# RWKV-style recurrence on one core: scores in column tiles of 64 tokens with r placed per head

## The chip, the cores and the metric

The kernel runs on one core of one Trainium2 chip. The metric is the device time of one execution in microseconds (us). Before the change it was 3697.69 us, the median of three runs between 3695.16 and 3704.74.

## The reference

One layer: `x = x + attention(layernorm(x))`, then `x = x + ffn(layernorm(x))`, for 4096 tokens of 1024 channels in float32. The part that the change touches is the recurrence of the attention, with 16 heads of 64 channels:

```
w = exp(-exp(dd))                       # decay per token and channel
def step(S, (r_t, k_t, v_t, w_t)):      # S: one 64x64 state per head
    kv    = k_t[..., :, None] * v_t[..., None, :]
    out_t = einsum('bhn,bhnm->bhm', r_t, u * kv + S)
    return kv + w_t[..., :, None] * S, out_t
out = scan(step, 0, (r, k, v, w))       # over 4096 tokens
out = (out - mean) * rsqrt(var + EPS)   # per head
out = (out * ln_gamma + ln_beta) * g
return einsum('bta,ca->btc', out, W_o)
```

The other phases (token mixing, the projections to r, k, v and g, and the ffn with a sum of eight factor matrices) stay as they are.

## The kernel before

The program has four phases with a barrier of all engines between them: front, streams, recurrence, ffn. TensorE does the matmuls (each is a load of the stationary operand and a matmul proper), VectorE, ScalarE and GpSimd the elementwise work, SyncE starts the transfers. Each engine runs its own list of instructions in order, and waits on semaphores where it needs another's result.

The recurrence phase (`recurrence_phase`) cuts the 4096 tokens into 32 chunks of 128. Chunks 0 to 5 and 30 to 35 (the last four only drain the pipeline) are written out, and chunks 6 to 29 are a loop whose pass holds two chunks (`steps`, `eng.Fori`). One call of `body(i, ...)` on each engine does parts of up to five chunks: the levels of chunk i, keys, outputs and state of i - 1, norm and gate of i - 2, and the projection with W_o of i - 3 and i - 4.

Within a chunk the scores (r of token t against k of an earlier token s, with the decays between them) are built in seven levels. At level l the tokens are blocks of 2^l; a right block's r meets the k of its left neighbour. Between levels VectorE multiplies the right blocks of r by the decay of their left neighbour (`scale_r`), and GpSimd multiplies the left blocks of k by the decay of the right one (`scale_k`), so level l + 1 waits for both. On TensorE (`level`) levels 0 to 4 are 64 small matmuls each: for 8 channel blocks b, 2 heads j in a block (64 rows each) and 4 token quarters q, a stationary tile of 32 tokens of k and 16 moving columns of r. Level 5 is 32 matmuls of 32 tokens by 32 columns, level 6 is 16 matmuls of 64 by 64. In float32 each of them is issued as two loads and two matmuls; transposes and the f32r matmuls of the projection are issued as one of each.

The results go to PSUM in two pairs of banks used in turn (`pair_of`, `LEVEL_USE`). VectorE takes what is valid out of them with a mask into `near` (`copy_level`, levels 0 to 4; `copy_diagonal` adds the bonus term u), ScalarE spreads `near` into the score matrix `at` (`spread_near`) and copies levels 5 and 6 there directly (`copy_fifth`, `copy_sixth`). `outputs` multiplies r by the state and `at` by v; `state_part` makes the chunk's new state from the transposed keys (`turn_keys`, `copy_keys`); `turn_norm`, `scale_norm`, `gate`, `y_high` and `y_low` prepare the projection, whose 48 matmuls of 512 columns (`project`) TensorE does in seven blocks between the levels (`SECOND`, `FIRST`).

## Time and profile before

| | |
|---|---|
| median of three runs | 3697.69 us |
| the profiled execution | 3710.23 us, span 3708.4 us |
| granted TensorE clock, mean | 0.91 |
| busy, of the span | TensorE 3262.0 us (88%), its loads 2479.4 (67%), VectorE 1869.6 (50%), ScalarE 1022.5 (28%), GpSimd 1072.9 (29%) |
| instructions | 98838, of them 41312 matmuls and 41312 loads |

In the page's row of the span in 40 slices the recurrence is slices 22 to 35. A digit is the busy share of a slice in tenths, PEclk the clock that TensorE was granted in tenths of full speed (half is 1.2 GHz, full is 2.4 GHz):

```profile
PE   6999599999999999889995788878778888859999
PEclk9998599999999999999996688888888888979999
```

A group of rows of a time line merges instructions of one kind that follow each other: start, duration, engine (PE is TensorE, DVE is VectorE, ACT is ScalarE, POOL is GpSimd), the line of the program, the tiles out<-in, the count after x, and in brackets the idle time ahead of the first and what ended it. "Issue" means that the profile shows nothing that the engine waited for.

### The profile page before, as it was taken

To read this page: it belongs to the slowest core of one execution; us is meant where nothing else is said; L and a number is where in the kernel's file an instruction comes from. 1 tells how busy PE (TensorE), PEld (TensorE's weight loads), DVE (VectorE), ACT (ScalarE), POOL (GpSimd) and SP (SyncE) were. 2 spreads that over 40 slices of the span, in tenths; PEclk is the share of its full clock that TensorE was granted. 3 is DMA by queue.
4 is the path that set the end of the run, shared out by engine and by line. 5 is a ranking of instruction groups with operands and counts; after the bars stand their busy time and mean duration, and the time that the engine had idled before them with its cause. 6 is when DMAs were issued, how large, how long until landed. Compare 5 with 4: busy or idle time off the path is not lost. (4 is left out here: it accounts for less than half of the span.)

```text
span 3708.4 us, 98838 instructions
## 1 busy us (share of the span) xinstructions
PE 3262.0 (88%) x41312; PEld 2479.4 (67%) x41312; DVE 1869.6 (50%) x2545; ACT 1022.5 (28%) x1845; POOL 1072.9 (29%) x685
## 2 busy tenths in 40 slices
PE   6999599999999999889995788878778888859999
PEld 2222278888888888668884666666666666748887
DVE  6764354565456555454433655555555555533332
ACT  3553322222223222222211323223223223322221
POOL 1110143344433443233322323323223323202121
PEclk9998599999999999999996688888888888979999
DMA  6543453353335333333313333323333333232221
GB/s 198 166 142 101 124 166 123 120 169 126 125 121 171 123 122 123 115 120 122 120 68 94 115 94 95 107 89 100 91 92 96 100 94 98 83 114 85 85 90 68
DMA packets 332956, 422.28 MB, mean 114 GB/s; under 512 B 32792, under 2 KB 198040, under 8 KB 332600
## 3 DMA queue, kind: packets, MB, share of 16 engines
q1 hardware_dynamic: 332600, 416.80, 35.7%
q8 instruction: 313, 5.13, 0.6%
q14 instruction: 43, 0.35, 0.0%
HBM read 270.43 MB, written 144.71 MB: 112 GB/s over the span
## 5 line engine op out<-in xcount | busy, mean ns | idle before, releaser
L694 POOL TENSOR_TENSOR p_xx<-p_h 128x512 f32<-128x512 f32 x256 | 392.3, 1533 | 1042.0 <-DVE p_prod L746 872.4
L855 PE MATMUL p_out<-p_hi,p_whi 128*128 128x512 f32 x1536 | 604.2, 393 | 5.3 <-DVE p_wlo L733 5.3
L855 PE MATMUL p_out<-p_lo,p_whi 128*128 128x512 f32 x1536 | 605.0, 394 | 0.0
L855 PE MATMUL p_out<-p_hi,p_wlo 128*128 128x512 f32 x1536 | 604.2, 393 | 0.0
L1097 POOL TENSOR_TENSOR r_kb<-r_kb,r_decays 128x512 f32<-128x512 f32 x192 | 312.7, 1629 | 723.4 <-PE r_a L1433 586.8
L746 DVE SCALAR_TENSOR_TENSOR p_prod<-p_mix,p_maa,p_xx 128x512 f32<-128x512 f32 x256 | 192.1, 750 | 631.7 <-issue 463.3
L1433 PE MATMUL r_a<-r_rb,r_kb 64*32 64x16 f32 x20480 | 229.9, 197 | 197.5 <-issue 158.2
L1433 PEld LDWEIGHTS r_a<-r_rb,r_kb 64*32 64x32 f32 x20480 | 205.0, 116 | 296.5 <-issue 295.8
L1146 DVE TENSOR_TENSOR r_rb<-r_rb,r_decays 128x512 f32<-128x512 f32 x192 | 133.7, 696 | 490.1 <-PE r_a L1433 444.1
L807 ACT ACTIVATE p_stage<-p_out 128x512 f32<-128x512 f32 x256 | 153.1, 598 | 777.7 <-PE p_out L855 777.7
L738 DVE TENSOR_TENSOR p_lo<-p_xf,p_hi 128x512 fp32r<-128x512 f32 x256 | 365.0, 1434 | 0.2
L855 PEld LDWEIGHTS p_out<-p_hi,p_whi 128*128 128x128 f32 x1536 | 291.6, 190 | 69.3 <-issue 5.8
L855 PEld LDWEIGHTS p_out<-p_hi,p_wlo 128*128 128x128 f32 x1536 | 291.5, 190 | 64.6
L855 PEld LDWEIGHTS p_out<-p_lo,p_whi 128*128 128x128 f32 x1536 | 291.6, 190 | 62.8
L799 ACT CAST p_hi<-p_xf 128x512 fp32r<-128x512 f32 x256 | 158.9, 621 | 325.9 <-DVE p_xf L751 325.9
L1527 PE MATMUL r_w<-r_wohi,r_yhi 128*128 128x512 f32 x512 | 228.2, 446 | 4.8 <-DVE r_xb L1228 4.7
L1527 PE MATMUL r_w<-r_wolo,r_yhi 128*128 128x512 f32 x512 | 207.5, 405 | 25.1 <-issue 25.1
L1527 PE MATMUL r_w<-r_wohi,r_ylo 128*128 128x512 f32 x512 | 214.5, 419 | 0.0
L855 PE MATMUL p_out<-p_whi,p_hi 128*128 128x512 f32 x512 | 201.5, 393 | 14.1 <-DVE p_lo L738 14.0
L1792 PE MATMUL o_f<-o_wfhi,o_hhi 128*128 128x512 f32 x512 | 205.8, 402 | 0.0
L1794 PE MATMUL o_f<-o_wfhi,o_hlo 128*128 128x512 f32 x512 | 203.0, 396 | 0.0
L1793 PE MATMUL o_f<-o_wflo,o_hhi 128*128 128x512 f32 x512 | 202.9, 396 | 0.0
(136 smaller groups left out, 5156.8 us busy)
## 6 DMA issues: line engine op xcount, KB each, us to landing
p_h<-hT SPq DMA_DIRECT2D x256, 256.5 KB, 2.9
p_factor<-in_factors SPq DMA_DIRECT2D x128, 256.0 KB, 2.8
n_x<-in_hidden SPq DMA_DIRECT2D x32, 512.0 KB, 6.1
hT<-n_h SPq DMA_DIRECT2D x64, 256.0 KB, 2.9
wT<-n_stage SPq DMA_DIRECT2D x64, 256.0 KB, 2.1
kT<-p_stage SPq DMA_DIRECT2D x64, 256.0 KB, 2.1
rT<-p_stage SPq DMA_DIRECT2D x64, 256.0 KB, 2.1
gT<-p_stage SPq DMA_DIRECT2D x64, 256.0 KB, 2.1
```

Of the source, the lines that this page charges most:

```text
L694: pool.tensor_tensor(xx[:, b % 2, :], h[:, b, 0:WIN], h[:, b, 1:WIN + 1], ALU.subtract).then_inc(xx_ready.sem, 1)
L738: dve.tensor_tensor(lo[:, parity, b, :], xf[:, b % 2, :], hi[:, parity, b, :].bitcast(F32), ALU.subtract).then_inc(lo_ready.sem, 1)
L746: dve.scalar_tensor_tensor(prod[:, b % 2, :], ps_mix[b % 2][:], maas[:, s, b:b + 1], xx[:, b % 2, :], ALU.add, ALU.mult).then_inc(prod_rea ...
L799: act.copy(hi[:, parity, b, :], xf[:, b % 2, :]).then_inc(hi_ready.sem, 1)
L807: act.activation(stage[:, b % 4, :], ps_out[b % 4][:], function).then_inc(copied.sem, 1)
L855: mm = pe.matmul(ps_out[n % 4][:], left, right, start=b == 0 and xs is hi and ws is w_hi, stop=b == CB - 1 and xs is lo)
L1097: pool.tensor_tensor(left, left, by(right_decay, left.shape), ALU.mult).then_inc(k_done.sem, 1)
L1433: mm = pe.matmul(bank[QUAD * q:QUAD * q + QUAD, j, HEAD * b:HEAD * b + QUAD // 2], kb[rows, parity, b, QUAD * q:QUAD * q + QUAD], right[ro ...
L1527: mm = pe.matmul(ps_w[:], left[:, own, b, :], right[:, b, cols], start=n == 0, stop=n == 3 * CB - 1)
L1792: pe.matmul(ps_f[g][:], h_hi[:, parity, b, :], wf_hi[:, b, cols], start=b == 0, stop=False)
L1793: pe.matmul(ps_f[g][:], h_hi[:, parity, b, :], wf_lo[:, b, cols], start=False, stop=False)
L1794: mm = pe.matmul(ps_f[g][:], h_lo[:, parity, b, :], wf_hi[:, b, cols], start=False, stop=b == CB - 1)
```

## The change

The scores of two heads are computed by one matmul over all 128 rows. For that the right blocks of r are copied at each level into a tile `rbd` in which the first head's rows hold its r in columns 0 to 63 and zeros in 64 to 127, and the second head's the other way round (`place_r` on ScalarE, two copies of 64 partitions by 512 elements a level, in two buffers used in turn). `scale_r` waits for the placing in place of the matmuls. Levels 0 to 5 all become 16 matmuls of a stationary tile of 64 tokens by 64 moving columns (32 for each head), level 6 becomes 8 matmuls of 64 tokens by 128 columns. `near`, its masks and the masked copies are twice as wide, and there are six such copies in place of five; `copy_fifth` is gone, and `spread_near` makes two copies of 64 tokens in place of four of 32. The pairs of banks become four single banks, and the bonus sums move into one of them. In `outputs` the chunk's own scores are 32 matmuls of 64 tokens in place of 64 of 32. On VectorE the diagonal is copied one level earlier, `y_low` one level later, all of `block_decays` stand at level 3, and `gate` comes last. The projection's blocks hold 5, 2, 2, 8 and 7 matmuls in place of 6, 2, 2, 8 and 6. A pass of the loop over two chunks has 482 matmuls in place of 1074.

```diff
-        LOW = 5
+        LOW = 6

         ident = sb("ident", [P, P])
-        masks = sb("masks", [P, LOW + 2, QUAD // 2], I32)
...
+        rbd = sb("rbd", [P, 2, CB, 2 * HALF])
-        near = sb("near", [P, H, QUAD])
+        near = sb("near", [P, H, HALF])
-        ps_a = [ps(f"a{n}", [P, 2, 512]) for n in range(2)]
+        ps_a = [ps(f"a{n}", [P, 512]) for n in range(4)]
...
-        LEVEL_USE, KEYS, TURNED = (0, 2, 3, 4, 6, 7, 8), 1, 5
-
-        def pair_of(parity, use):
-
-            return ps_a[(parity + use) % 2]
-
-        def by_bank(ap):
-
-            return ap.rearrange("p (j x o) r -> p j x o r", j=2, o=2)
+        LEVEL_USE, SUMS, KEYS, TURNED = (0, 4, 5, 6, 9, 10, 11), 1, 2, 7
+
+        def bank_of(use):
+
+            return ps_a[use % 4]
...
             def scale_r(i, parity, l):
-                dve.wait_ge(a_done.sem, a_done.now(i, l))
+                dve.wait_ge(rbd_done.sem, rbd_done.now(i, l))
...
-            def copy_level(i, parity, l):
+            def copy_level(i, l):
                 dve.wait_ge(a_done.sem, a_done.now(i, l))
-                if l == 3:
+                if l == 2:
                     dve.wait_ge(diag_done.sem, diag_done.now(i))
                 elif l:
                     dve.wait_ge(cp_done.sem, cp_done.now(i, l - 1))
                 hop(dve, passed)
                 dst = near[:].rearrange("p h (n u s) -> p h n u s", u=2, s=1 << l)[:, :, :, 1, :]
                 msk = masks[:, l, :].rearrange("p (n s) -> p n s", s=1 << l).unsqueeze(1)
-                bank = pair_of(parity, LEVEL_USE[l]).rearrange("p j (b r) -> p (j b) r", r=HEAD)[:, :, :QUAD // 2]
-                src = bank.rearrange("p h (n s) -> p h n s", s=1 << l)
+                src = bank_of(LEVEL_USE[l])[:].rearrange("p (h n s) -> p h n s", h=H, s=1 << l)
                 dve.copy_predicated(dst, msk.to_broadcast(dst.shape), src).then_inc(cp_done.sem, 1)
...
-                        copy_level(i, parity, l)
+                        copy_level(i, l)
                     if l == 0 and has(i, 2):
                         normed(i)
-                    if l == 1 and has(i, 3):
-                        y_low(i, parity)
                     if l == 1 and has(i, 1):
                         decay_state(i, parity)
-                    if l == 2 and has(i):
+                    if l == 1 and has(i):
                         copy_diagonal(i)
+                    if l == 2 and has(i, 3):
+                        y_low(i, parity)
                     if l == 3 and ahead:
-                        block_decays(i, pair, parity, 1, range(2))
+                        block_decays(i, pair, parity, 1, range(LEVELS))
                     if l == 4 and has(i, 1):
                         head_variances(i)
-                    if l == 5 and has(i, 2):
-                        gate(i)
                     if l == 5 and has(i, 1):
                         add_state(i, parity)
                     if l == 6 and ahead:
                         products(i, pair, parity, 1)
-                    if l == 6 and ahead:
-                        block_decays(i, pair, parity, 1, range(2, LEVELS))
+                    if l == 6 and has(i, 2):
+                        gate(i)
...
+            def place_r(i, parity, l):
+                if l:
+                    act.wait_ge(r_done.sem, r_done.now(i, l - 1))
+                if l >= 2:
+                    act.wait_ge(a_done.sem, a_done.now(i, l - 2))
+                else:
+                    act.wait_ge(a_done.sem, a_done.now(i - 1, LEVELS - 2 + l))
+                for j in range(2):
+                    rows = slice(HEAD * j, HEAD * j + HEAD)
+                    right = halves(rb[rows, parity], l)[:, :, :, 1, :]
+                    dst = rbd[rows, (l + parity) % 2, :, HALF * j:HALF * j + HALF]
+                    placed = act.copy(dst.rearrange("p b (n s) -> p b n s", s=1 << l), right)
+                placed.then_inc(rbd_done.sem, 1)
+            def place_first(i, pair, parity, of):
+                q = (parity + of) % 2
+                act.wait_ge(r_loaded[q], 16 * (use_of(pair, parity, of) + 1))
+                place_r(i + of, q, 0)
...
-                for q in range(P // QUAD):
-                    rows = slice(QUAD * q, QUAD * q + QUAD)
+                for q in range(2):
+                    rows = slice(HALF * q, HALF * q + HALF)
                     spread = act.copy(at[rows, parity, :, rows], near[rows, :, :])
                 spread.then_inc(near_done.sem, 1)
...
+            place_first(0, 0, 0, 0)
+
             def body(i, pair, parity):
                 if has(i):
+                    place_r(i, parity, 1)
                     copy_sums(i)
                 if has(i, 1):
-                    copy_keys(i, parity)
+                    copy_keys(i)
                 if has(i, 3):
                     y_high(i, parity)
                 if has(i):
+                    place_r(i, parity, 2)
                     copy_turned(i)
+                    place_r(i, parity, 3)
+                    place_r(i, parity, 4)
                 if has(i, 1):
                     squares(i)
+                if has(i):
+                    place_r(i, parity, 5)
                 if has(i, 2):
-                    scale_norm(i, parity, 0)
-                    scale_norm(i, parity, 1)
+                    scale_norm(i, 0)
+                    scale_norm(i, 1)
+                if has(i):
+                    place_r(i, parity, 6)
+                if has(i, 1):
+                    root(i)
+                if has(i) and has(i, -1):
+                    place_first(i, pair, parity, 1)
                 if has(i):
                     spread_near(i, parity)
-                if has(i, 1):
-                    root(i)
-                if has(i):
-                    copy_fifth(i, parity)
                     copy_sixth(i, parity)
...
-            def wait_pair(i, l):
+                pe.transpose(bank_of(SUMS)[:, CHUNK:CHUNK + P], turned[:], ident[:]).then_inc(d_done.sem, 1)
+            def wait_bank(i, l):
                 if l == 0:
-                    pe.wait_ge(wide_done.sem, wide_done.now(i - 1, 0))
+                    pe.wait_ge(yt_done.sem, old(yt_done, i, 3))
                 elif l == 2:
-                    pe.wait_ge(kt_copied.sem, kt_copied.now(i - 1))
-                elif l == 5 and has(i, 2):
-                    pe.wait_ge(yt_done.sem, yt_done.now(i - 2))
+                    pe.wait_ge(d_copied.sem, d_copied.now(i))
+                elif l == 3:
+                    pe.wait_ge(kt_copied.sem, kt_copied.now(i - 1, 0))
+                elif l == 6 and has(i, 2):
+                    pe.wait_ge(yt_done.sem, yt_done.now(i - 2, 0))
                 else:
-                    pe.wait_ge(cp_done.sem, cp_done.now(i, {1: 0, 3: 1, 4: 3, 5: 2, 6: 4}[l]))
+                    pe.wait_ge(cp_done.sem, cp_done.now(i, {1: 0, 4: 2, 5: 3, 6: 1}[l]))
             def level(i, pair, parity, l):
                 if l == 0:
                     pe.wait_ge(kw_loaded[parity], 32 * (pair + 1))
-                    pe.wait_ge(r_loaded[parity], 16 * (pair + 1))
                 else:
                     pe.wait_ge(k_done.sem, k_done.now(i, l - 1))
-                    pe.wait_ge(r_done.sem, r_done.now(i, l - 1))
-                wait_pair(i, l)
-                hop(pe, level_open)
-                bank = pair_of(parity, LEVEL_USE[l])
-                right = halves(rb[:, parity], l)[:, :, :, 1, :]
+                pe.wait_ge(rbd_done.sem, rbd_done.now(i, l))
+                wait_bank(i, l)
+                bank, placed = bank_of(LEVEL_USE[l]), rbd[:, (l + parity) % 2].rearrange("p b (j r) -> p b j r", j=2)
                 for b in range(CB):
-                    x, odd = divmod(b, 2)
                     if l < LOW:
-                        n = (QUAD // 2) >> l
-                        for j in range(2):
-                            rows = slice(HEAD * j, HEAD * j + HEAD)
-                            for q in range(P // QUAD):
-                                mm = pe.matmul(bank[QUAD * q:QUAD * q + QUAD, j, HEAD * b:HEAD * b + QUAD // 2],
-                                               kb[rows, parity, b, QUAD * q:QUAD * q + QUAD],
-                                               right[rows, b, n * q:n * q + n], start=True, stop=True)
-                    elif l == 5:
-                        for j in range(2):
-                            rows = slice(HEAD * j, HEAD * j + HEAD)
-                            for k in range(2):
-                                low = QUAD * (2 * k + odd)
-                                mm = pe.matmul(bank[low:low + QUAD, j, P * x:P * x + QUAD],
-                                               kb[rows, parity, b, HALF * k:HALF * k + QUAD],
-                                               right[rows, b, k], start=True, stop=True)
+                        for q in range(2):
+                            rows = slice(HALF * q, HALF * q + HALF)
+                            mm = pe.matmul(bank[rows, HALF * b:HALF * b + HALF], kb[:, parity, b, rows],
+                                           placed[:, b, :, HALF // 2 * q:HALF // 2 * q + HALF // 2],
+                                           start=True, stop=True)
                     else:
-                        for j in range(2):
-                            rows = slice(HEAD * j, HEAD * j + HEAD)
-                            mm = pe.matmul(bank[HALF * odd:HALF * odd + HALF, j, P * x:P * x + HALF],
-                                           kb[rows, parity, b, :HALF], right[rows, b, 0], start=True, stop=True)
+                        x, odd = divmod(b, 2)
+                        mm = pe.matmul(bank[HALF * odd:HALF * odd + HALF, P * x:P * x + P], kb[:, parity, b, :HALF],
+                                       placed[:, b], start=True, stop=True)
                 mm.then_inc(a_done.sem, 1)
...
-                        for c in range(0, P, QUAD):
-                            mm = pe.matmul(ps_o[c:c + QUAD, j, HEAD * b:HEAD * b + HEAD],
-                                           at[:, own, CB * j + b, c:c + QUAD],
+                        for c in range(0, P, HALF):
+                            mm = pe.matmul(ps_o[c:c + HALF, j, HEAD * b:HEAD * b + HEAD],
+                                           at[:, own, 2 * b + j, c:c + HALF],
...
-            SECOND = {0: range(6), 1: range(6, 8), 2: range(8, 10), 3: range(10, 18), 4: range(18, 24)}
+            SECOND = {0: range(5), 1: range(5, 7), 2: range(7, 9), 3: range(9, 17), 4: range(17, 24)}
```

On TensorE, the head of an odd chunk in the loop: scores of level 0, bonus sums, transposed keys, then level 1, the turned sums, and the first half of outputs. Before:

```order
 L1433 MATMUL r_a<-r_rb,r_kb 32x16 x64
 L1394 MATMUL r_s<-r_rk,r_bonus 32x128 x8
 L1510 MATMUL r_a<-r_ident,r_kb 128x128 x8
...
 L1433 MATMUL r_a<-r_rb,r_kb 32x16 x64
 L1401 MATMUL r_s<-r_ident,r_turned 128x128
 L1478 MATMUL r_o<-r_state,r_rb 128x64 x8
 L1483 MATMUL r_o<-r_vb,r_at 32x64 x32
```

And now:

```order
 L1448 MATMUL r_a<-r_rbd,r_kb 64x64 x16
 L1413 MATMUL r_a<-r_rk,r_bonus 32x128 x8
 L1517 MATMUL r_a<-r_ident,r_kb 128x128 x8
...
 L1448 MATMUL r_a<-r_rbd,r_kb 64x64 x16
 L1420 MATMUL r_a<-r_ident,r_turned 128x128
 L1482 MATMUL r_o<-r_state,r_rb 128x64 x8
 L1487 MATMUL r_o<-r_vb,r_at 64x64 x16
```

The order of the groups is the same; a level has 16 matmuls where it had 64, and a half of outputs 16 where it had 32.

On VectorE, levels 1 and 2 of a chunk in the loop (`r_rb` is r, `r_near` the scores of nearby tokens, `r_dsb` the bonus terms). Before:

```order
 L1146 TENSOR_TENSOR r_rb<-r_rb,r_decays 128x256x2
 L1161 COPY_PREDICATED r_near<-r_masks,r_a 128x128x2
 L1220 TENSOR_TENSOR r_ylo<-r_yt,r_yhi 128x1024
 L1178 TENSOR_TENSOR r_state<-r_state,r_decays 128x512
 L1146 TENSOR_TENSOR r_rb<-r_rb,r_decays 128x128x4
 L1161 COPY_PREDICATED r_near<-r_masks,r_a 128x64x4
 L1169 COPY_PREDICATED r_near<-r_masks,r_dsb 128x512
```

And now:

```order
 L1147 TENSOR_TENSOR r_rb<-r_rb,r_decays 128x256x2
 L1161 COPY_PREDICATED r_near<-r_masks,r_a 128x256x2
 L1178 TENSOR_TENSOR r_state<-r_state,r_decays 128x512
 L1169 COPY_PREDICATED r_near<-r_masks,r_dsb 128x1024
 L1147 TENSOR_TENSOR r_rb<-r_rb,r_decays 128x128x4
 L1161 COPY_PREDICATED r_near<-r_masks,r_a 128x128x4
 L1220 TENSOR_TENSOR r_ylo<-r_yt,r_yhi 128x1024
```

The diagonal's copy now stands ahead of level 2's scaling of r, and `y_low` behind level 2's copy.

## Rows read from the trace of the kernel before

**Rows 1.** Busy time by stretch: window, length, busy us of each engine, clock, DMA
```profile
600.00:1900.00 1300.00, 1269.80 (x5496) 1040.06 (x5495) 675.85 (x704) 298.28 (x470) 501.96 (x317) 0.99 0.40 127
2160.00:3240.00 1080.00, 882.63 (x27470) 711.42 (x27470) 586.93 (x871) 324.69 (x743) 318.23 (x190) 0.85 0.32 94
```
**Rows 2.** Waits, 2160 to 3240 us: waiting line, releaser, total, times, longest
```profile
POOL r_kb L1097 <- PE r_a L1433: 630.8, 135, 9.1
PE r_a L1433 <- issue: 135.3, 89, 5.4
```
**Rows 3.** DMA queues, 2160 to 3240 us: kind, packets, MB, share
```profile
q8 instruction: 240, 3.93, 1.5%
```
**Rows 4.** DMA queues, 600 to 1900 us, the streams phase
```profile
q8 instruction: 21, 0.34, 0.1%
```
**Rows 5.** Time line of TensorE in the loop, 2500 to 2580 us
```profile
2519.18 1.38 PE L1433 MATMUL r_a<-r_rb,r_kb 64*32 64x16 f32 x123 [2.52 <-issue]
2522.22 0.29 PE L1433 MATMUL r_a<-r_rb,r_kb 64*32 64x16 f32 x5 [1.66 <-issue]
2522.45 1.08 PE L1394 MATMUL r_s<-r_rk,r_bonus 128*32 128x128 f32 x16
...
2528.99 1.11 PE L1478 MATMUL r_o<-r_state,r_rb 64*128 64x64 f32 x16 [0.22 <-issue]
2530.03 1.10 PE L1483 MATMUL r_o<-r_vb,r_at 128*32 128x64 f32 x64
2531.06 0.50 PE L1527 MATMUL r_w<-r_wohi,r_yhi 128*128 128x512 f32 x1
...
2542.48 1.35 PE L1433 MATMUL r_a<-r_rb,r_kb 64*32 64x16 f32 x128
2543.77 1.09 PE L1500 MATMUL r_a<-r_ident,r_nrm 128*128 128x128 f32 x8
...
2550.25 1.42 PE L1461 MATMUL r_s<-r_vb,r_kt 128*64 128x64 f32 x32
2551.60 0.76 PE L1441 MATMUL r_a<-r_rb,r_kb 64*32 64x32 f32 x64
2552.28 0.50 PE L1527 MATMUL r_w<-r_wohi,r_yhi 128*128 128x512 f32 x1
...
2555.23 0.69 PE L1447 MATMUL r_a<-r_rb,r_kb 64*64 64x64 f32 x32
...
2560.68 0.64 PE L1394 MATMUL r_s<-r_rk,r_bonus 128*32 128x128 f32 x16
2561.25 1.09 PE L1510 MATMUL r_a<-r_ident,r_kb 128*128 128x128 f32 x8
2562.10 0.48 PE L1527 MATMUL r_w<-r_wohi,r_yhi 128*128 128x512 f32 x1
```
**Rows 6.** Time line of TensorE: level 0 of chunks 0, 6, 30; keys of 31
```profile
1985.47 1.43 PE L1433 MATMUL r_a<-r_rb,r_kb 64*32 64x16 f32 x128 [19.81 <-DMA r_rb<-rT]
...
2200.89 1.21 PE L1433 MATMUL r_a<-r_rb,r_kb 64*32 64x16 f32 x123
...
3154.73 1.15 PE L1433 MATMUL r_a<-r_rb,r_kb 64*32 64x16 f32 x114
...
3227.19 1.04 PE L1510 MATMUL r_a<-r_ident,r_kb 128*128 128x128 f32 x8
```
**Rows 7.** VectorE by line and shape, 2160 to 3240 us
```profile
L1161 DVE COPY_PREDICATED r_near<-r_masks,r_a 128x256 f32<-128x256 int32 x135 | 74.4, 551 | 0.0
L1169 DVE COPY_PREDICATED r_near<-r_masks,r_dsb 128x512 f32<-128x512 int32 x27 | 29.9, 1107 | 4.1 <-DVE r_near L1161 3.7
```
**Rows 8.** Time line of VectorE: the masked copy of level 0
```profile
2561.45 0.75 DVE L1161 COPY_PREDICATED r_near<-r_masks,r_a 128x256 f32<-128x256 int32 x1
```
**Rows 9.** ScalarE by line and shape, 2160 to 3240 us
```profile
L1298 ACT COPY r_at<-r_near 32x512 f32<-32x512 f32 x108 | 66.6, 616 | 58.8 <-DVE r_near L1161 57.8
L1309 ACT COPY r_at<-r_a 32x256 f32<-32x256 f32 x108 | 39.2, 363 | 3.4 <-PE r_a L1441 2.4
```
**Rows 10.** GpSimd by line and shape, 2160 to 3240 us
```profile
L1097 POOL TENSOR_TENSOR r_kb<-r_kb,r_decays 128x512 f32<-128x512 f32 x163 | 265.9, 1631 | 619.8 <-PE r_a L1433 500.7 <-PE r_a L1441 62.0 <-PE r_a L1447 57.1
L1097 POOL TENSOR_TENSOR r_kb<-r_kb,r_wb 128x512 f32<-128x512 f32 x27 | 53.6, 1986 | 130.1 <-PE r_a L1433 130.1
```

100 lines of the change are left out of this document (48 added, 52 removed).

## The prediction

> **What bounds the kernel now.** I read, in this order, the page's slices, the busy time in stretches, the waits, the DMA queues, and then one loop pass of TensorE in order of time. The slices show TensorE at 90% or more nearly everywhere except in the recurrence, from about 1985 to 3280 us, where the granted clock is lower too; [rows 1] give it in numbers. Over 1080 us, which is 27 chunks, TensorE is busy 882.6 us at a clock of 0.85, and VectorE 587, ScalarE 325 and GpSimd 318. So no other engine is near its limit (21.7, 12.0 and 11.8 us of 40 us a chunk), and TensorE itself is idle for 197 us, 7.3 us a chunk. The waits [rows 2] put the largest part of that idle time on "issue": no semaphore of another engine released it. The time line [rows 5] shows what it is. A group for level 0 runs 123 of its 128 instructions, stops for 1.66 us, and runs the other five; nothing in the code waits inside a group. GpSimd and VectorE, whose large waits name the score matmuls as releaser, are victims.
>
> The cause must be that instructions arrive too slowly. [Rows 3]: in these 1080 us the instruction queue moved 240 blocks, 3.93 MB, so 16.4 KB each, one per 4.5 us, 8.9 blocks a chunk. In the streams phase [rows 4] the same queue moved 21 blocks in 1300 us, although TensorE was busy 98% of the time. A pass of a streams loop holds 400 matmuls by its code, each a load and a matmul, about 800 instructions, and is evidently kept. A pass of the recurrence loop is not. Its f32 matmuls issue two loads and two matmuls each ([rows 5]: the 16 matmuls of L1461 are x32), transposes and the f32r projections one of each: 472 x 4 + 65 x 2 = 2018 a chunk, 4036 a pass, plus some 80 waits. At 16.4 KB for 256 instructions (64 B each; 4116/2/256 = 8.0 blocks a chunk plus what is refetched at the jump back, against 8.9 seen) that is the whole stream, fetched anew each time. Every 4.5 us gives 256 instructions: 8.9 x 4.5 = 40 us a chunk. Delivery sets the pace of this loop.
>
> The Trainium skill ("Runtime: NRT & Kernel Launch", section on instruction fetch mechanics) says that the store of TensorE is 128 KiB, 2048 instructions, refilled in blocks of 16 KiB; the block size agrees with 240 blocks of 3.93 MB. The same section says that the fetch is hidden by the sequencer's own pace, which speaks against this change: by it the gaps would be something else. The stop at 123 of 128 does not agree.
>
> **What the work costs when nothing is late.** Starts in [rows 5], at full clock: a level of 128 small instructions 1.3 us (2542.48 to 2543.77); 32 of 128x64 by 64 columns 1.35 (2550.25 to 2551.60); level 5 0.68; level 6 0.62, by its busy time of 0.69 less the pipelined end; twelve projections 2.95 (2552.28 to 2555.23), so 48 in seven blocks 12.4; sums 0.57 and keys 0.85 (2560.68, 2561.25, 2562.10), the norm's transposes the same 0.84, the turned sums 0.3; half of outputs 1.04 + 1.03 (2528.99, 2530.03, 2531.06). Sum of before: 5 x 1.3 + 0.68 + 0.62 + 0.57 + 0.85 + 0.3 + 4.14 + 0.84 + 1.35 + 12.4 = 28.3 us. A loop chunk takes (3154.73 - 2200.89)/24 = 39.7 us [rows 6]. The 11.4 us between are 7.3 idle and 4.1 at half clock (the sums take 1.08 us at 2522.45 and 0.65 at 2560.68).
>
> **The change, on TensorE.** Levels 0 to 5 become 16 matmuls of 128x64 by 64 columns, 32 instructions: exactly the shape of L1461, so 1.35 us each. That is 0.05 more for five levels and 0.67 more for level 5: the four-fold drop in matmuls gives TensorE nothing by itself, as a small one costs 10 ns and a large one 42. Level 6 becomes 16 instructions with 128 columns; between 16 x 42 ns = 0.68 and twice that, I take 1.06. The chunk's own scores in outputs go from 64 instructions of 32 columns to 32 of 64 columns: 1.35 for 1.03, twice. Sum: 8.1 + 1.06 + 0.57 + 0.85 + 0.3 + 2.08 + 2.7 + 0.84 + 1.35 + 12.4 = 30.3 us, 2.0 more than before. As L1461 also ran in less than 1.35 us in places, the eight groups might be 0.2 shorter each, 28.7; I keep the loop's own figure.
>
> Instructions: 176 x 4 + 65 x 2 = 834 a chunk, 1668 a pass, some 1750 with waits. In an unrolled stretch that is 3.4 blocks of 4.5 us, 15 us a chunk, well under 30. In the loop the question is whether the pass stays in the store like the 800 of the streams or is fetched anew like the 4116. Both ends are rows, and I take "kept", as nothing in the trace shows a kept loop paying for its jump. (By the 2048 instructions that the Trainium skill gives in the section named above, a pass of 1750 would be kept as well.) Even when fetched anew, only the jump back would be felt, 2.52 us of idle time before level 0 [rows 5] and the half clock behind it (the level 0.6 longer, the sums 0.4, the keys 0.9, the projections behind them up to 1.0), at most 2.9 us: 5.4 a pass, 2.7 a chunk.
>
> **On the other engines.** VectorE: copies of a level go from 256 to 512 elements, five to six. Level 0 costs 0.75 now [rows 8], the mean of five is 0.551 [rows 7], so two at about 1.32 and four between 0.7 and 0.86; the diagonal, 1.11 at 512, doubles. Together about 7.6 us for 3.85: 21.7 + 3.8 = 25.5 a chunk. ScalarE: 14 placing copies of 64x512; the nearest rows are 0.616 for 32x512 and 0.363 for 32x256 [rows 9], so 0.6 each (up to 1.0 if strides hurt), 8.4; spreading near takes 2 x 1.06 for 4 x 0.62, and the four copies of level 5 go (1.45): 12.0 + 8.4 - 0.4 - 1.45 = 18.6. GpSimd is untouched: 1.63 us from the end of a level to the next [rows 10], 1.99 for level 0, behind which TensorE always has at least 2.8 us of other work. All are below 30.3, so the cost is nothing if no chain of hand-overs is longer than TensorE's work beside it. The two longest: (a) from the end of level 1, VectorE copies it (1.32), decays the state (0.68), copies the diagonal (2.16; the turned sums were copied meanwhile), scales r (0.69), ScalarE places it (1.2), with hand-overs 6.4 us; TensorE does the turned sums, both output halves, level 2 and four projections first, 7.8 us. (b) From the end of level 5: copy, add state, scale r, products 2.07, gate 2.08, add input, scale r of level 0 (0.83), place 1.2, 9.3 us to level 1 of the next chunk; TensorE has 11.1 us. Behind a late placing queue ScalarE's squares and norm scalings, and level 3 or 1 on TensorE waits for it. If the placing cost 2 us instead of 1.2, (a) would still be 0.6 us inside.
>
> **Sum.** A loop chunk 30.5 us (30.3 and 0.2 for hand-overs): 24 x (39.7 - 30.5) = 221. Chunks 30 and 31, 72.5 us now [rows 6], 61: 11. Chunks 0 to 5, 215.4 now: the first three have TensorE waiting for GpSimd at the lower clock in either version and gain perhaps 6; the next three, which are delivery-bound, 27. At the start, one more fill of 2048 elements and the first placing lie on the path, +2.6. The rest is untouched. In all -263. The profiled execution took 3710.2 us (span 3708.4), 12.5 above the median of the runs; 3697.7 - 263 = **3435 us**.
>
> **Rivals.**
> 1. *The pass is fetched anew and the jump back stays*: 12 passes x 5.4 = 65, so 3500. For it: 1750 is nearer to the unkept 4116 in kind than to 800, since the store's end is not seen here. Against: in the streams no gap at the jump at all. The Trainium skill, same section, has a rule that a taken branch whose target lies outside the two-block window forces a fetch; by it this rival holds. The streams' 800 instructions are more than two blocks, and 21 blocks in 1300 us [rows 4] do not agree with it.
> 2. *The ring of VectorE and ScalarE binds*: strided placing near 1.0 us a copy, or copies slower than doubled, with 25.5 us of VectorE in one queue. At 33.5 us a chunk, 3 x 29 = 87: 3521.
> 3. *Slower*: the gaps are hand-overs that the profile does not name. Then 7.3 us idle and the half clock stay, TensorE's own work grows by 2.0 us in 32 chunks: 3697.7 + 64 = 3762, more if placing is exposed. It decides from the moment that a chunk needs over 39.7 us. Against it is every stop in the middle of a group.
>
> **Chances.** Forecast 0.57, rival 1 0.22, rival 2 0.13, rival 3 0.05, nothing of these 0.03. The low bound is the forecast with the shorter groups, 3435 - 29 x 1.7 = 3385; the high one takes in rivals 1 and 2, 3545. A measurement here can tell about 0.3% from no change (11 us). Faster 0.93, same 0.02, slower 0.05.
>
> **What would show it.** In the trace of after: instruction blocks in the loop near zero (forecast) or some 3.6 to 4 a chunk (rival 1, with about 2.5 us idle before level 0 of even chunks only); no "issue" stop inside a group; level groups of 1.35 us; granted clock of the recurrence at 0.97 or more; chunk period 30.5; waits of TensorE for ScalarE's r_rbd absent, where rival 2 has them at levels 1, 3 or 5. The forecast is wrong if TensorE's groups of 128x64 cost over 1.5 us, if stops stay in mid-group, or if the clock stays near 0.85.

## The result, and the profile after

The changed kernel takes 3399.29 us, the median of four runs (3397.79 to 3402.45); the kernel before took 3698.76 in four runs (3695.16 to 3704.74). The ratio is 0.919, with a 95% interval of 0.9174 to 0.9206: about 299.5 us less. The profiled executions, on which the accounts below rest, took 3399.11 and 3710.23 us, a difference of 311.1; that is some 12 us more than the medians differ, as the profiled execution of before was a long one. The forecast was 3435 (-263), the range 3385 to 3545.

The page of the changed kernel: busy time of each engine with its share and its count of instructions, then the slices of the two rows that the change moved.

```profile
PE 3135.3 (92%) x22368; PEld 2382.2 (70%) x22368; DVE 1887.1 (56%) x2578; ACT 1238.6 (36%) x2101; POOL 972.8 (29%) x685
...
PE   5999769999999999996999957999999999969999
...
PEclk9999579999999999997999967999999999979999
```

In the kernel before, the 14 slices from the 22nd to the 35th, which hold the recurrence, were all below nine tenths for TensorE. Now the recurrence shows a 5 and a 7 where it begins, and then nines to its end; the clock row has lost its run of sixes and eights there.

Busy time in one stretch of the loop of the changed kernel (PE, PEld, DVE, ACT, POOL, then granted clock, DMA share, GB/s), and the instruction queue and the largest waits in the same stretch (waiting line, releaser, total, times, longest):

```profile
2160.00:2900.00 740.00, 717.49 (x10758) 580.46 (x10756) 566.11 (x848) 478.35 (x905) 222.88 (x180) 1.00 0.43 129
```

```profile
q8 instruction: 112, 1.84, 1.0%
```

```profile
POOL r_kb L1098 <- PE r_a L1448: 439.8, 154, 4.4
ACT r_rbd L1286 <- DVE r_rb L1147: 233.4, 102, 3.0
DVE r_near L1161 <- PE r_a L1448: 98.1, 114, 2.8
...
PE r_a L1413 <- issue: 16.5, 11, 1.7
...
PE r_a L1448 <- issue: 6.0, 11, 0.8
```

The answer to [rows 1]: TensorE busy 97% of the stretch in place of 82%, at a clock of 1.00 (the 2.4 GHz level) in place of 0.85. The answer to [rows 3]: 112 blocks in 740 us, one per 6.6 us where it was one per 4.5. The answer to [rows 2]: all of TensorE's idle time, 197 us in 1080 of which 135 were "issue" ahead of the small score matmuls, has become 22.5 in 740, and it falls in two places, once each at each of the eleven jumps back in the loop (12 passes). The first three rows are other engines: GpSimd and VectorE wait for TensorE, ScalarE for VectorE's scaling of r. They cost nothing while TensorE is the bound.

The time line of TensorE through one pass (start, duration, line, count, idle time ahead); the pass runs from 2456.25 to 2513.94, 57.7 us for two chunks:

```profile
2456.25 1.15 PE L1448 MATMUL r_a<-r_rbd,r_kb 128*64 128x64 f32 x32 [0.29 <-issue]
2457.34 0.63 PE L1413 MATMUL r_a<-r_rk,r_bonus 128*32 128x128 f32 x13
2459.39 0.41 PE L1413 MATMUL r_a<-r_rk,r_bonus 128*32 128x128 f32 x3 [1.43 <-issue]
2459.74 1.09 PE L1517 MATMUL r_a<-r_ident,r_kb 128*128 128x128 f32 x8
...
2461.93 1.15 PE L1448 MATMUL r_a<-r_rbd,r_kb 128*64 128x64 f32 x32
2463.01 0.33 PE L1420 MATMUL r_a<-r_ident,r_turned 128*128 128x128 f32 x1
...
2485.74 1.15 PE L1448 MATMUL r_a<-r_rbd,r_kb 128*64 128x64 f32 x32
...
2513.94 1.15 PE L1448 MATMUL r_a<-r_rbd,r_kb 128*64 128x64 f32 x32 [0.47 <-issue]
```

Level 1 starts at 2461.93 and its successor at 2463.01: a level takes 1.08 us. From the second chunk's level 0 (2485.74) to the stop ahead of the next pass (2513.94 - 0.47 = 2513.47) are 27.7 us, all of it work. The first chunk takes 29.5 us and holds the stop of 1.43 inside the bonus sums; the other one, 0.29 here, stands just ahead of its level 0. Two chunks of 27.7 are 55.4, the pass is 57.7: what the jump back costs is 2.3 us.

Where the 311 us went, from the starts that answer to [rows 6] (level 0 of chunk 0, of chunk 6 and of chunk 30, keys of chunk 31):

```profile
1990.66 1.97 PE L1448 MATMUL r_a<-r_rbd,r_kb 128*64 128x64 f32 x32 [23.16 <-ACT r_rbd L1286]
...
2169.36 1.15 PE L1448 MATMUL r_a<-r_rbd,r_kb 128*64 128x64 f32 x32
...
2860.74 1.15 PE L1448 MATMUL r_a<-r_rbd,r_kb 128*64 128x64 f32 x32
...
2915.97 1.04 PE L1517 MATMUL r_a<-r_ident,r_kb 128*128 128x128 f32 x8
```

| stretch | before, us | after, us | difference | forecast |
|---|---|---|---|---|
| before level 0 of chunk 0 | 1985.5 | 1990.7 | +5.2 | +2.6 |
| chunks 0 to 5 | 215.4 | 178.7 | -36.7 | -33 |
| 24 chunks of the loop | 953.8 (39.7 each) | 691.4 (28.8 each) | -262.4 | -221 (30.5 each) |
| chunk 30 to keys of 31 | 72.5 | 55.2 | -17.3 | -11 |
| sum | | | -311.2 | -263 |

Behind the keys of chunk 31 nothing has changed: 481.2 us to the end before, 481.3 after.

### The profile page after: what moved, and what is told of

Read it like the earlier page. It is cut to its first block and busy times, and to the rows that moved or that the text cites. A ratio compares the mean times of both kernels' runs of the same rounds, so it can differ in the third digit from the quotient of the medians.

```text
span 3397.3 us, 61365 instructions
## 1 busy us (share of the span) xinstructions
PE 3135.3 (92%) x22368; PEld 2382.2 (70%) x22368; DVE 1887.1 (56%) x2578; ACT 1238.6 (36%) x2101; POOL 972.8 (29%) x685
## 5 line engine op out<-in xcount | busy, mean ns | idle before, releaser
L1286 ACT COPY r_rbd<-r_rb 64x512 f32<-64x512 f32 x448 | 282.7, 631 | 327.0 <-DVE r_rb L1147 303.2
L1098 POOL TENSOR_TENSOR r_kb<-r_kb,r_decays 128x512 f32<-128x512 f32 x192 | 226.7, 1181 | 562.5 <-PE r_a L1448 468.2
L1448 PEld LDWEIGHTS r_a<-r_rbd,r_kb 128*64 128x64 f32 x6144 | 207.7, 145 | 118.6 <-issue 110.8
L1448 PE MATMUL r_a<-r_rbd,r_kb 128*64 128x64 f32 x6144 | 232.2, 232 | 63.5 <-ACT r_rbd L1286 39.0
L1161 DVE COPY_PREDICATED r_near<-r_masks,r_a 128x512 f32<-128x512 int32 x192 | 178.1, 928 | 131.8 <-PE r_a L1448 126.8
L1533 PE MATMUL r_w<-r_wohi,r_yhi 128*128 128x512 f32 x512 | 213.9, 418 | 4.8 <-DVE r_xb L1228 4.7
L1533 PE MATMUL r_w<-r_wohi,r_ylo 128*128 128x512 f32 x512 | 207.2, 405 | 0.0
```

What stands on the lines that cost most here:

```text
L1098: pool.tensor_tensor(left, left, by(right_decay, left.shape), ALU.mult).then_inc(k_done.sem, 1)
L1161: dve.copy_predicated(dst, msk.to_broadcast(dst.shape), src).then_inc(cp_done.sem, 1)
L1286: placed = act.copy(dst.rearrange("p b (n s) -> p b n s", s=1 << l), right)
L1448: mm = pe.matmul(bank[rows, HALF * b:HALF * b + HALF], kb[:, parity, b, rows], placed[:, b, :, HALF // 2 * q:HALF // 2 * q + HALF // 2], s ...
L1533: mm = pe.matmul(ps_w[:], left[:, own, b, :], right[:, b, cols], start=n == 0, stop=n == 3 * CB - 1)
```

## The experiments

The theory on record for before is A: blocks of 256 instructions arrive at a fixed pace, one per 4.5 us, and a chunk of before needs 8.9 of them. Its rival, C, is that the idle time is hand-overs that the profile doesn't name. For after, the open questions are what the jump costs, how long a pass is kept, and what the new wait of `scale_r` (on the placing in place of the matmuls) is worth. Twelve kernels ran, in three groups on one chip each, beside runs of before (medians 3708.54, 3706.17 and 3703.46); each ratio is to the before of its own group. b_fewer and the three a_pass kernels ran twice each, the others four to ten times; the ratios carry their intervals.

### Fewer instructions, same hand-overs (b_fewer)

```diff
-                            for q in range(P // QUAD):
+                            for q in range(P // QUAD) if isinstance(i, int) and i == 0 else (b % 4,):
```

> The kernel before, but levels 0 to 4 issue 16 of their 64 matmuls in every chunk but the first (one token quarter for each channel block and head), so most near scores are stale and the output is not the reference's. Instructions go from 2018 to 1058 a chunk; every wait and hand-over stays. Theory A: 1098 with waits, 4.3 blocks and 0.9 refetched, 5.2 x 4.46 = 23 us, no longer the limit; TensorE's work of 28.3 - 4.9 = 23.4 us or a chain of levels sets 24 to 28 us a chunk, about 3290 to 3410 us. Theory C: the 7.3 us of gaps stay and the work shrinks by 4.9: 34.8 us a chunk, 3550.

Measured 3405.71 us, ratio 0.9181 (0.9161 to 0.9202): inside A's range, far from C's. Waits, copies, scalings and their order are those of before; only the count of small matmuls in levels 0 to 4 fell, and with it most of the near scores are left out, so its output is not the reference's. The same chain of hand-overs fits in a chunk of 30.4 us in place of 39.7 (from one level 0 of GpSimd's to the next, over the loop), where fixed hand-overs would have left 34.8, so the hand-over theory falls. Three quarters of five levels at 1.3 us are 4.9 us of matmuls; the other 4.4 us of the 9.3 were stops and half clock. A had the supply no longer the limit; the stops shrank, but they did not go. Waits from 2300 to 2750 us (waiting line, releaser, total, times, longest):

```profile
PE r_a L1433 <- issue: 21.0, 7, 3.2
PE r_w L1527 <- issue: 19.8, 8, 3.5
PE r_o L1478 <- issue: 15.7, 9, 2.9
```

That is 3.8 us a chunk without a releaser, in a pass that still fetches 10 blocks.

### The jump back (a_straight, b_straight)

```diff
+        def straight(eng, body):
+
+            for i in range(NCH + 4):
+                body(i, i // 2, i % 2)
...
-            steps(pe, body)
+            straight(pe, body)
```

TensorE's list is written out for all chunks, so that it has no jump; nothing else changes.

> The kernel after, with TensorE's list of the recurrence written out for all chunks. In the trace of after an even chunk, behind a jump, takes 30.0 us and an odd one 27.7; stops of 0.3 to 0.5 us ahead of level 0 and of 1.1 to 1.7 us inside the bonus sums stand only behind the jump. If they are the price of the jump (the pass is fetched anew): -2.3 x 12 = -28 us, 3371, and the blocks fall from about 4.3 to 3.5 a chunk. If they are waits of another kind: no change, 3399.

> The kernel before, with TensorE's list of the recurrence written out for all chunks (no loop and no jump on TensorE; the other engines keep their loop). Theory A: the supply still binds, but what is refetched at the jump (8.9 blocks a chunk where 8.2 are needed) is not: loop chunks go from 39.7 us to the 36.6 of chunk 30, which was written out before: -75 us, 3624. Theory that the supply is only slow at jumps: gaps inside the groups vanish, 28.3 to 31 us a chunk, below 3500. Theory C: no change.

a_straight: 3369.86 us, ratio 0.9086 (0.9069 to 0.9102), 29.4 us under the changed kernel's median and as expected. The two were measured in different groups, and by their ratios it is 38 us; in the traces a chunk of the loop takes 27.7 us in place of 28.8, which is 27 us. The windows of a_straight and of the changed kernel over the same 450 us of the loop:

```profile
2300.00:2750.00 450.00, 450.00 (x6729) 365.34 (x6730) 355.89 (x534) 302.46 (x571) 141.15 (x114) 1.00 0.46 135
```

```profile
2300.00:2750.00 450.00, 433.85 (x6458) 350.32 (x6457) 343.70 (x520) 289.58 (x547) 134.87 (x109) 1.00 0.43 128
```

Without the jump TensorE has no idle time left; 450 us hold 4% more matmuls. And an unrolled chunk of after, whose 3.4 blocks all have to be fetched, isn't slowed by that. So the 2.3 us are the jump's, 25 us for eleven jumps. This version beats both kernels.

b_straight: 3669.0 us, ratio 0.9892 (0.9876 to 0.9909), a gain of 40 us where A expected 75. Before has its stops without any jump too. Its time line of TensorE shows what they are:

```profile
2433.97 0.32 PE L1488 MATMUL r_o<-r_vb,r_at 128*32 128x64 f32 x8
2435.26 0.99 PE L1488 MATMUL r_o<-r_vb,r_at 128*32 128x64 f32 x56 [0.96 <-issue]
2436.18 0.50 PE L1532 MATMUL r_w<-r_wohi,r_ylo 128*128 128x512 f32 x1
2436.51 0.40 PE L1532 MATMUL r_w<-r_wohi,r_yhi 128*128 128x512 f32 x1
2436.84 0.76 PE L1438 MATMUL r_a<-r_rb,r_kb 64*32 64x16 f32 x69
2439.04 0.74 PE L1438 MATMUL r_a<-r_rb,r_kb 64*32 64x16 f32 x59 [1.44 <-issue]
```

Between the two stops stand 56 + 1 + 1 + 69 = 127 matmuls, each with its load: 254 instructions, and with the waits a block of 256. From the first start behind one stop to the first behind the next are 3.8 us, of which 2.3 are work. Counting a stop where over 0.5 us pass between the starts of two instructions of TensorE's list, there are 152 between 2000 and 3200 us, and 112 of them fall at one and the same place in the count of 256. That is the delivery of instructions seen directly.

### What the pass may hold (a_pass1600, a_pass1500, a_pass1080)

```diff
                         for q in range(2):
+                            if 2 * b + q >= 11 and not (isinstance(i, int) and i == 0):
+                                continue
```

The three kernels differ in that number: 13, 11 and 2 of the 16 matmuls of each of levels 0 to 5 are issued and the rest of the scores left out, which makes a pass of some 1600, 1510 and 1080 instructions by the code. (The traces show 1587 and 1491 for the first two, and 1731 for the changed kernel's 1750.)

> The kernel after, but levels 0 to 5 issue 13 of their 16 matmuls in every chunk but the first (stale scores, output not the reference's). A pass has some 1600 instructions: at 1510 no block was fetched in the loop, at 1750 8.7 a pass. Kept: no blocks, no stop at the head of a pass, 3399 - 29 (stops) - 24 x 0.65 (work) = about 3350. Fetched anew: some 8 blocks a pass, about 3380.

> The kernel after, but levels 0 to 5 issue 11 of their 16 matmuls in every chunk but the first, so parts of the scores are stale and the output is not the reference's. A pass of TensorE's loop has some 1510 instructions in place of 1750. If a pass of this size is kept: no instruction blocks in the loop, no stop at its head. If the loop is fetched anew as at 1750: some 7.7 blocks a pass, and the stops of together 1.6 to 2.2 us behind the jump stay. Time 3399 less 2 us a chunk of work if TensorE still sets the pace: about 3335.

> The same with 2 of the 16 matmuls a level: some 1080 instructions a pass, output not the reference's. The streams' passes of about 800 are kept. Kept here: no blocks in the loop, no stop at its head; fetched anew: some 6 blocks a pass. Chunk time set by the chains between the engines or by TensorE's 22 us, about 24 us, 3270 to 3300.

Measured 3347.35 us (ratio 0.9045, interval 0.9009 to 0.9081), 3324.27 (0.8969, 0.8934 to 0.9003) and 3363.07 (0.9073, 0.9025 to 0.9122). The instruction queue of a_pass1600 over 2200 to 2800 us (a_pass1500 reads the same, a_pass1080 has one block):

```profile
q8 instruction: 2, 0.03, 0.0%
```

So a pass of 1600 is kept whole, and one of 1750 is fetched anew: 112 blocks in 740 / 57.7 = 12.8 passes are 8.7 a pass, more than the 6.8 that it holds. Of these kernels none keeps a part of its pass; the limit lies somewhere between the two lengths, and no run stands between them. On a_pass1080 the instruction count is out of the way entirely and yet it is slower than a_pass1500; the expectation of 3270 to 3300 missed. Its window shows the next bound:

```profile
2300.00:2750.00 450.00, 404.67 (x4121) 309.11 (x4120) 419.15 (x543) 304.96 (x575) 143.16 (x116) 0.94 0.44 136
```

VectorE is busy 93% of the time, and TensorE waits for `rbd` (33 times for 21.6 us in all in these 450) and is granted its full clock less often (0.94). A chunk takes 27.3 us, where a_pass1500's takes 26.2 and a_pass1600's 26.9. That is rival 2's ring, at 27.3 us a chunk with TensorE's clock falling, not at 33.5. It is no fixed length: VectorE has 22.0 us of work a chunk in a_pass1500 and 25.4 here, with the same operations. With the faster TensorE some of them now start while GpSimd is scaling, and take longer; the gate is one (2300 to 2750 us; it has a mean of 1218 ns in a_pass1500):

```profile
L1215 DVE TENSOR_TENSOR r_yt<-r_yt,r_gb 128x1024 f32<-128x1024 f32 x16 | 33.2, 2073 | 0.0
```

### The wait of scale_r (a_rwaits)

```diff
                 dve.wait_ge(rbd_done.sem, rbd_done.now(i, l))
+                dve.wait_ge(a_done.sem, a_done.now(i, l))
```

> The kernel after, with VectorE's scaling of r waiting for the level's matmuls as well as for the placing, as it did before. Then VectorE and GpSimd start together on the same matmul again. If their SBUF traffic is what slows both (GpSimd's scaling of k went from 1.63 to 1.19 us in after, VectorE's products from 2.07 to 1.22): GpSimd back to 1.5 to 1.65 us. If the wider r or another layout explains it: it stays near 1.2. The time: TensorE has 2.7 us or more behind every level, scaling and placing take 2.0, so within 0.3%, 3399 to 3409; if the freedom of r's chain mattered, +1 us a chunk, 3430.

Measured 3492.31 us, ratio 0.9426 (0.9398 to 0.9453): 93 us slower than the changed kernel (87 by the ratios), over both times that had been expected. GpSimd's scaling did not slow down either, it has a mean of 1.14 us where 1.5 to 1.65 or 1.2 had been expected; VectorE's did. With r tied to the end of the level's matmuls again, VectorE and GpSimd scale at the same moment. Time lines of a_rwaits, VectorE and GpSimd:

```profile
2403.41 1.60 DVE L1148 TENSOR_TENSOR r_rb<-r_rb,r_decays 128x512 f32<-128x512 f32 x1
```

```profile
2403.40 1.06 POOL L1098 TENSOR_TENSOR r_kb<-r_kb,r_decays 128x512 f32<-128x512 f32 x1 [3.28 <-PE r_a L1449]
```

GpSimd started 0.01 us earlier and took 1.06 us; VectorE's scaling took 1.60, which is that and 0.54. The rows by shape are these (count, then busy and mean ns), that of a_rwaits from 2300 to 2750 us and the changed kernel's from 2160 to 2900 us:

```profile
L1148 DVE TENSOR_TENSOR r_rb<-r_rb,r_decays 128x512 f32<-128x512 f32 x87 | 129.2, 1485 | 38.8 <-issue 37.4
```

```profile
L1147 DVE TENSOR_TENSOR r_rb<-r_rb,r_decays 128x512 f32<-128x512 f32 x155 | 106.3, 686 | 2.9
```

Six scalings by 0.8 us are 4.8 us of VectorE a chunk, and each lies between a level and the placing of the next. TensorE then waits for the placing, a row that the changed kernel doesn't have:

```profile
PE r_a L1449 <- ACT r_rbd L1287: 21.8, 51, 1.0
```

So the early release of r, made possible because the placed copy is what TensorE reads, is part of the change's gain: from the first chunk's level 0 on GpSimd to the last's a chunk takes 31.8 us here and 28.9 in the changed kernel, 2.9 us more in each, which is 89 of the 93.

### The tiles of outputs (a_out32, b_out64)

```diff
-                        for c in range(0, P, HALF):
+                        for c in range(0, P, QUAD):
```

a_out32 puts the 32-column tiles back into the changed kernel's `outputs` (the row shown); b_out64 puts 64-column tiles into before's.

> The kernel after with one part of it undone: outputs' own scores in tiles of 32 tokens again, 64 matmuls a chunk in place of 32, 128 instructions a chunk more (a pass of about 2000). Work on TensorE within 0.1 us a chunk. With the levels in 16 matmuls each no block of 256 instructions holds less than 4 us of work, so by the law of one block ahead nothing stops outside the jump: 3399 to 3410, at most +0.3 us a chunk. A constant rate of one block per 4.5 us gives nothing either. If outputs' tiles carried part of the gain by themselves: +1 us a chunk, 3430.

> The kernel before, with one part of the change alone: the chunk's own scores in outputs are multiplied in tiles of 64 tokens (32 matmuls) in place of 32 tokens (64 matmuls). TensorE's own work stays within 0.1 us a chunk (32 instructions of 128x64 take 0.98 us in the trace of after, 64 of 128x32 took 1.03 before), its instructions go from 2018 to 1890 a chunk. Theory A (the supply of instructions sets the pace, one block of 256 per 4.46 us): half a block less, 2.2 us a chunk in some 28 chunks, -62 us, 3637 us. Theory B (TensorE's own matmul time sets it): -3 us, 3696. Theory C (unnamed hand-overs between engines make the gaps): no change, 3699 within 8.

a_out32: 3399.18 us, 0.9183 (0.9154 to 0.9212), the changed kernel's time. b_out64: 3699.61, 0.9973 (0.9959 to 0.9986), 10 us where A expected 62. The tiles of `outputs` carry nothing in after and next to nothing in before. No run gives the kernel before the new tiles of the levels alone, and none takes out the four single banks or the new order on VectorE, so what these carry of the gain by themselves is not shown.

### Where in the chunk the instructions stand (b_spread, b_straight_spread, b_straight_out64)

b_out64 and b_straight had come out at a sixth and half of what a fixed pace gives. If blocks are asked for only one ahead, what counts is not their number but how dense the instructions are: a long projection (one instruction in 115 ns) buys nothing for the 256 that follow in 1.3 us. b_spread moves projections between the dense levels (and VectorE's adding of the first half's input to level 2):

```diff
-            SECOND = {0: range(6), 1: range(6, 8), 2: range(8, 10), 3: range(10, 18), 4: range(18, 24)}
-            FIRST = {5: range(12), 6: range(12, 24)}
+            SECOND = {2: range(8), 3: range(8, 16), 4: range(16, 24)}
+            FIRST = {5: range(7), 6: range(7, 14)}
+            REST = {0: range(14, 19), 1: range(19, 24)}
```

> The kernel before, with the 48 projection matmuls of a chunk put elsewhere in TensorE's list: 7 and 7 of the first half behind levels 5 and 6, its last 5 and 5 behind levels 0 and 1 of the next chunk, the second half 8, 8 and 8 behind levels 2, 3 and 4 (VectorE adds the first half's input at level 2). All work and all instructions stay, 10 more projections (2.5 us) lie between the dense levels 0 to 4 and 10 fewer behind levels 5 and 6. Theory A (a rate: 4.46 us a block wherever it is used): no change, 3699 within 10. Theory A' (no credit: the next block is asked for only when one has been used up, so a block costs the longer of its own work and some 3.6 us, and slow stretches do not pay for dense ones): 2.5 us a chunk of gaps are filled, 30 chunks, -75 us or 0.980; half of it at least. Theory C (hand-overs): no change or slower, as less work lies behind levels 5 and 6.

> The kernel before with TensorE's list written out (ratio 0.989 alone) and the projection spread as in the run before (ratio 0.997 in the loop, where the stops behind the jump grew to 2.8 + 2.4 + 2.2 us a pass). In the traces stops stand only at every 256th instruction, and end 1.3 to 1.4 us behind the end of a block's transfer, which starts 1.05 us or more behind the entry into the block before. Walking the list by that law (a block cannot be entered less than 4.0 us behind the entry into the last, no credit) gives 35.0 us a chunk as written out and 33.4 spread: -1.6 us in some 28 chunks, -44 us against b_straight, ratio to before 0.977. Theory A (a constant rate of blocks): as b_straight, 0.989.

> The kernel before with TensorE's list written out and outputs in tiles of 64 tokens: 128 instructions a chunk fewer, the same work. By the law of one block ahead at 4.0 us: 33.0 us a chunk for 35.0, -54 us against b_straight, ratio 0.975. Constant rate: half a block of 4.7 us, -2.4 us a chunk, 0.971. If instructions cost nothing there: 0.989. In the loop the same edit gave only 0.997; if it is the loop's jump that ate the rest, it shows here.

b_spread: 3695.78 us, 0.9973 (0.9959 to 0.9987), 10 us less. b_straight_spread: 3660.93, 0.9889 (0.9858 to 0.992), no gain over b_straight. b_straight_out64: 3633.42, 0.9821 (0.979 to 0.9853), between the expectations. Spreading gave next to nothing, as the fixed pace had it for both kernels; but for b_out64 and b_straight_out64 (26 us under b_straight by the ratios) the fixed pace said 62 and some 67 us. "One block per 4.0 us, one ahead" misses the other way round: 44 us for spreading and 54 for the tiles. Neither gives the sizes. The time line of b_spread around its jump shows one reason: the stops there grew to 2.8, 2.2 and 1.75 us.

```profile
2429.86 0.24 PE L1433 MATMUL r_a<-r_rb,r_kb 64*32 64x16 f32 x5 [2.79 <-issue]
...
2432.33 1.37 PE L1433 MATMUL r_a<-r_rb,r_kb 64*32 64x16 f32 x123 [2.23 <-issue]
...
2436.02 1.07 PE L1394 MATMUL r_s<-r_rk,r_bonus 128*32 128x128 f32 x12 [1.75 <-issue]
```

The second is a new wait in b_straight_spread, from 2300 to 2750 us:

```profile
PE r_a L1438 <- DVE r_near L1166: 9.5, 8, 1.7
```

The waits on "issue" did fall, from 79.3 us of these 450 in b_straight to 65.5, but TensorE now waits 9.5 us for VectorE's copies in these 450, which b_straight does not there. So part of what spreading gave was taken back by a hand-over. A third reason stands in the windows of b_straight_spread. A group of level 0 there (2463.43) runs 124 of 128 and then stops for 4.17 us, and the stretch ahead of that stop compares with one of the same chunk thus (DMA share is the last number but one):

```profile
2462.64:2466.40 3.76, 2.02 (x127) 1.51 (x127) 1.29 (x2) 0.00 (x0) 0.00 (x0) 0.81 1.09 299
2478.00:2482.00 4.00, 2.91 (x68) 2.21 (x56) 1.09 (x1) 1.09 (x2) 0.51 (x1) 1.00 0.09 23
```

In the first the kernel's own loads of 512 KB keep all DMA engines busy, in the second hardly any. For the blocks of b_straight's loop I took the delay from TensorE's entry into the block before to the start of the transfer, and the share that other transfers took of the DMA engines in that time: 99 blocks with under 1.2 us delay had a share of 0.07, 41 with 1.2 to 2 us 0.13, and 51 with over 2 us 0.64. Late blocks and the kernel's own loads go together. It is a correlation: no run moved the loads, so whether they cause the delay is open, and so is the exact size of each step from before to b_straight, b_out64 and b_spread.

## Why the prediction was right, and where it wasn't

**What bounds before: right.** Delivery of instructions, not hand-overs. b_fewer shows it by time, and the stops 256 instructions apart in b_straight show it in place. The figure "one block per 4.5 us" was not a rate of the chip, though. In b_straight two dense blocks follow at 3.8 us (the lines above), and over 450 us of its loop 95 blocks came, one per 4.7. The expectations by a fixed pace (62 us for b_out64, 75 for b_straight) were too large by 52 and 35. The figure is the mean over one pattern of dense and sparse stretches, jumps and loads, and could be applied to before only. The prediction used it for after only to say that 3.4 blocks fit well under 30 us, which a_straight bears out.

**A level at 1.35 us: wrong, and the largest term.** It measured 1.08 (2461.93 to 2463.01). The prediction read it in [rows 5] from L1461's start, 2550.25, to the next group's, 2551.60. In that group the trace of before has 0.27 us between two starts, at 2550.83, where the others of its kind are 0.05 apart; it is too short to be shown as a row of its own in the time line. Without it the group is 1.13 us, and one of L1461's groups behind the loop, at 3218.93, took 1.12. So the sum had the delivery's delay in it as work. Six levels and both halves of the scores in outputs at 1.35 were 10.8; at 1.08 they are 8.6. The state part, 1.35 in the sum, took 0.98. Taken together with level 6 (1.03) the work of a chunk is 27.7 us in place of 30.3. The note "L1461 also ran in less than 1.35 us in places" was in the prediction and was put aside; it gave the low end, 3385, which the result lies close to. With the 0.2 for hand-overs, which weren't needed either, the loop's 24 chunks were costed 67 us too high by this; the next miss takes 25 of them back, and 41 us are what the table shows. TensorE's own work fell by 0.6 us a chunk (28.3 to 27.7), where the prediction had it grow by 2.0.

**"The pass is kept": wrong.** 8.7 blocks a pass were fetched. The step that failed is the one that took "kept", with no cost for the jump, because nothing in the trace showed a kept loop paying for it: the two lengths that the trace had, 800 and 4116, left 1750 open. The forecast for after was "near zero", and rival 1's (3.6 to 4 a chunk, idle time at level 0 of even chunks only) is what the trace shows, with 4.4 a chunk and the larger stop one group later, in the sums. The limit lies between 1600 and 1750 instructions. The Trainium skill ("Runtime: NRT & Kernel Launch", section "Instruction fetch mechanics") has 2048 instructions as the store, by which 1750 should have stayed; and a rule that a taken branch outside a window of two blocks forces a fetch, by which 1600, over six blocks, should have gone. The runs agree with neither: 2 blocks in 600 us at 1600, 112 in 740 us at 1750.

**The jump's price: right in kind, under half in size.** Rival 1 had 5.4 us a pass, 2.52 of idle time and 2.9 for the half clock behind it in [rows 5]. It is 2.3, and twelve passes have eleven jumps back, so 25 us; a_straight's loop is 27 us shorter. The 2.9 never came: the idle time was not followed by a lower clock, and the loop's granted clock stayed at 1.00. The idle time itself is 2.05 a jump (22.5 us in eleven); the other quarter of a microsecond I did not itemise.

**Small groups cost the same: nearly.** "The four-fold drop in matmuls gives TensorE nothing by itself": a level takes 1.08 after against 1.3 before, so for five levels 1.1 us of the 10.9 that a chunk gained. a_out32 shows the same for the tiles in outputs: with the delivery no longer binding they may be either size.

**VectorE 25.5 us a chunk, ScalarE 18.6, GpSimd 11.8 untouched.** Over 740 us, 25.65 chunks, they were 22.1, 18.65 and 8.7. ScalarE hit. The rows by shape in the changed kernel, line, count, busy, mean ns, idle time, of VectorE over these 740 us and of GpSimd over the whole span:

```profile
L1161 DVE COPY_PREDICATED r_near<-r_masks,r_a 128x512 f32<-128x512 int32 x154 | 143.7, 933 | 102.6 <-PE r_a L1448 98.1 <-issue 3.5
...
L1169 DVE COPY_PREDICATED r_near<-r_masks,r_dsb 128x1024 f32<-128x1024 int32 x26 | 34.0, 1307 | 0.0
L1135 DVE TENSOR_TENSOR r_rk<-r_rb,r_kb 128x1024 f32<-128x1024 f32 x26 | 31.7, 1220 | 0.0
L1215 DVE TENSOR_TENSOR r_yt<-r_yt,r_gb 128x1024 f32<-128x1024 f32 x26 | 31.7, 1220 | 0.0
```

```profile
L1098 POOL TENSOR_TENSOR r_kb<-r_kb,r_decays 128x512 f32<-128x512 f32 x192 | 226.7, 1181 | 562.5 <-PE r_a L1448 468.2
```

The copies cost 5.6 us a chunk as forecast (six at 0.93), the diagonal 1.31 in place of the 2.16 expected (a doubling that did not come), and the products and the gate 1.22 each where before had 2.07 and 2.08. The prediction kept those. Before, 2160 to 3240 us:

```profile
L1215 DVE TENSOR_TENSOR r_yt<-r_yt,r_gb 128x1024 f32<-128x1024 f32 x27 | 56.3, 2084 | 0.0
L1134 DVE TENSOR_TENSOR r_rk<-r_rb,r_kb 128x1024 f32<-128x1024 f32 x27 | 56.0, 2073 | 0.0
```

In before's loop each of them began while GpSimd was scaling; in the changed kernel's none did, from 2160 to 2900 us. The change moved VectorE's scaling away from GpSimd's, and `gate` to the end. That is also why "GpSimd is untouched" was wrong by over a quarter (1.18 in place of 1.63 us, [rows 10]). Behind TensorE neither is worth anything by itself; a_rwaits shows what the collision costs when VectorE is the one that suffers.

**No chain of hand-overs longer than the work beside it: right for after.** No wait of TensorE for `rbd` among the large ones. But the reason was more than the sums (a) and (b): with the faster TensorE the slack was smaller than thought (27.7 against their 30.3), and with r tied to the matmuls, as before, it would have been used up.

**Chunks 0 to 5: near, start +5.2 for +2.6.** No run looked at them by themselves.

In short: the mechanism (before is bound by delivery; after by its own work) was right, the sum was 48 us short of the 311 gained because a stop had been read as work, and one of its steps, that the pass stays, was wrong at a price of 25 us that the first miss more than covered. That 3435 came within 36 us of the result owes something to luck, as the two misses pull in opposite directions.

## What to carry to other kernels

When TensorE stops in the middle of a group that nothing waits in, count instructions between stops, and compare the instruction queue's blocks in a stretch with those in a loop that is known to be kept; if they differ by a factor of ten or more, as here, look first at merging small matmuls, and mind how long the loop's pass is (here a pass of 1600 instructions stayed and one of 1750 did not) or write that engine's list out. Don't take a group's duration from a kernel that is starved, unless its smallest instance is used: the starved one holds stops too short to see. And when an operation is released earlier than its partner on the other of VectorE and GpSimd, look what each costs alone.
